# An expert loop written out: index columns read in place, gathers eight ahead, the weighting one step later

## Chip, cores and metric

One core of a Trainium2 chip runs the whole program. The metric is device time in microseconds (us), the median of three runs. Engines: PE (TensorE; its weight loads, "PEld", are listed apart), DVE (VectorE), ACT (ScalarE), POOL (GpSimd), SP (SyncE, which issues plain DMAs).

## The reference

Causal attention with a residual, then a mixture of experts with a residual, over 8 x 512 tokens of 256 channels. Only the second half is touched here; the batch is handled in slices of 512 tokens when ranks are counted, and each of 64 experts takes up to 128 tokens.

```
x = x + attention(layernorm(x))
logits = layernorm(x) @ router_weight;  probs = softmax(logits)
topw, topi = top_k(probs, 8);  topw = topw / topw.sum()
# per expert e of 64, at most CAP = 128 tokens:
h  = silu(xe @ gate[e]) * (xe @ up[e])        # 256 -> 96
ye = h @ down[e]                              # 96 -> 256
out[tok] += ye * weight;   x = x + out
```

## The kernel before

The program has two parts. `attention` computes everything up to the router for batch after batch. It leaves a table in HBM (`table_d`, one row of 256 normalised channels and 64 expert weights for each token), an accumulator `acc[0]` that holds the residual, a second one `acc[1]` of zeros, and the rank of each expert's tokens (`first`). `experts`, the only function that the change touches, does the rest:

- PE turns the ranks into two tables of indices with one matmul; DVE writes them to SBUF as `src_idx` (L1011, rows of `table_d` to gather) and `dst_idx` (L1012, rows of the accumulator to add to), 128 partitions by 64 experts.
- POOL issues two indirect DMAs for each expert: a gather of 128 table rows into one slot of `xe` (L972), and an add of 128 weighted rows `ys` to an accumulator (L983). Even experts add to `acc[0]`, odd ones to `acc[1]`, and an add waits until the one before it on the same accumulator has landed. The order is a gather for expert e + LEAD, then the add of expert e, with LEAD = 6 and RING = 8 slots, so seven gathers stand ahead of the first add.
- PE transposes the rows of e + 1 (`turn`, L1108), computes gate and up of e (L1120), then the projection of e - 1 (`ps_y`, L1129).
- ACT copies the transposed rows to SBUF (L1070) and takes tanh of the gate (L1077).
- DVE, for each expert: copies one index column to `gidx` for the gather of e + LEAD (L1017), two operations for the hidden layer (L1025, L1028), copies the expert weight out of `xe` (`wcol`, L1033), waits for the add of e - 4, copies one column to `sidx` (L1037), waits for the projection, and writes `ys` (L1041).
- SP loads the weights of expert e + 24 when the projection of e + 1 is done, and at the end brings both accumulators back to SBUF (L948, L951); DVE sums them (L1060), ACT stores the result.

POOL, DVE and ACT run this as a loop over eight experts (two for ACT) with the first and last steps written out; PE and SP are written out as a whole. In POOL's code each DMA is preceded by a `sem_inc` on a semaphore that nobody waits for, which carries the wait.

Of the kernel before, what the change touches and what calls it, by code (L numbers as in the profile page):

```python
# [18 lines left out]
ALU = mybir.AluOpType  # L19
# [857 lines left out]


def experts(nc, acc, table_d, first, wts, s_w, load_expert, out):
    RING = 8  # L880
    LEAD = 6
    with ExitStack() as ctx:
        def sb(name, shape, dt=F32):
            return ctx.enter_context(nc.sbuf_tensor(name, shape, dt))

        def sem(name):
            return ctx.enter_context(nc.semaphore(name))
# [4 lines left out]
        ident = sb("ident2", [P, P])  # L892
        src_idx = sb("src_idx", [P, E], I32)
        dst_idx = sb("dst_idx", [P, E], I32)
        gidx = sb("gidx", [P, RING], I32)
        sidx = sb("sidx", [P, RING], I32)
        xe = sb("xe", [P, RING, ROWW])
        xeT = sb("xeT", [P, 2, CC, CAP])
        th = sb("th", [I, 2, CAP])
        gated = sb("gated", [I, 2, CAP])  # L900
        hT = sb("hT", [I, 2, CAP])
        wcol = sb("wcol", [P, 2])
        ys = sb("ys", [P, 4, C])
        sums = room[:, :].rearrange("p (n b t c) -> p n b t c", n=2, b=B, t=4)

        ps_idx = ctx.enter_context(nc.psum_tensor("ps_idx", [P, 512], F32))
# [1 line left out]
        ps_h = [ctx.enter_context(nc.psum_tensor(f"ps_h{n}", [P, 512], F32)) for n in range(2)]  # L908
        ps_y = [ctx.enter_context(nc.psum_tensor(f"ps_y{n}", [P, 512], F32)) for n in range(2)]

        s_passed = sem("passed2")
# [4 lines left out]
        s_idx = sem("idx_ready")  # L916
        s_gi = sem("gather_idx_ready")
# [36 lines left out]
        @block.gpsimd  # L954
        def _(pool):
            pool.memset(ident[:, :], 0.0).then_inc(s_cf, 1)
            pool.memset(pick[:, :], 0.0).then_inc(s_cf, 1)
            pool.memset(spread[:, :], 0.0).then_inc(s_cf, 1)
            pool.wait_ge(s_cf, 3)
            pool.affine_select(out=ident[:, :], in_=ident[:, :], compare_op=ALU.not_equal, fill=1.0, base=0,  # L960
                               pattern=[[-1, P]], channel_multiplier=1).then_inc(s_cst, 1)
            for n in range(2):
                pool.wait_ge(s_cst, n + 1)
                half = pick[HALF * n:HALF * n + HALF, :]
                pool.affine_select(out=half, in_=half, compare_op=ALU.not_equal, fill=1.0, base=0,
                                   pattern=[[-1, E]], channel_multiplier=1).then_inc(s_cst, 1)

            def gather(e, k):

                pool.wait_ge(s_gi, e + 1)  # L970
                pool.sem_inc(s_passed, 1)
                pool.indirect_dma_start(out=xe[:, k, :], out_offset=None, in_=table_d,  # L972
                                        in_offset=bass.IndirectOffsetOnAxis(ap=gidx[:, k:k + 1], axis=0))\
                    .then_inc(s_xe[k], 16)

            def add(e, k):
                n = k % 2
                pool.wait_ge(s_ys, e + 1)

                if not (isinstance(e, int) and e < 2):  # L980
                    pool.wait_ge(s_sc[n], e * 8 - 8 * n)
                pool.sem_inc(s_passed, 1)
                pool.indirect_dma_start(out=acc[n], out_offset=bass.IndirectOffsetOnAxis(ap=sidx[:, k:k + 1], axis=0),  # L983
                                        in_=ys[:, k % 4, :], in_offset=None, bounds_check=N + CAP - 1,
                                        oob_is_err=True, compute_op=ALU.add).then_inc(s_sc[n], 16)

            for k in range(LEAD):
                gather(k, k)
            for k in range(RING):
                gather(k + LEAD, (k + LEAD) % RING)  # L990
                add(k, k)
            with pool.Fori(RING, E - 2 * RING + 1, RING) as e:
                for k in range(RING):
                    gather(e + (k + LEAD), (k + LEAD) % RING)
                    add(e + k, k)
            for k in range(RING):
                if k + LEAD < RING:
                    gather(E - RING + k + LEAD, k + LEAD)
                add(E - RING + k, k)
            pool.wait_ge(s_sc[0], 16 * E // 2)  # L1000
            pool.wait_ge(s_sc[1], 16 * E // 2)

        @block.vector
        def _(dve):
            dve.wait_ge(s_cst, 3)

            for n in range(2):
                dve.tensor_scalar(spread[HALF * n:HALF * n + HALF, HALF * n:HALF * n + HALF],
                                  first[HALF * n:HALF * n + HALF, :], float(N - T), None, ALU.add).then_inc(s_spr, 1)
            dve.wait_ge(s_idx_mm, 1)  # L1010
            dve.tensor_scalar(src_idx[:, :], ps_idx[:, 0:E], float(N - 1), None, ALU.min).then_inc(s_idx, 1)  # L1011
            dve.tensor_copy(dst_idx[:, :], ps_idx[:, 0:E]).then_inc(s_idx, 1)  # L1012
            dve.wait_ge(s_idx, 2)

            def index(e, k):

                dve.tensor_copy(gidx[:, k:k + 1], src_idx[:, bass.ds(e, 1)]).then_inc(s_gi, 1)  # L1017

            for k in range(LEAD):
                index(k, k)  # L1020

            def hidden(e, n):
# [8 lines left out]
            def weigh(e, k, first):  # L1031
                n = k % 2
                dve.tensor_copy(wcol[:, n:n + 1], xe[:, k, bass.ds(e + C, 1)]).then_inc(s_wc, 1)  # L1033
                if not first:

                    dve.wait_ge(s_sc[n], e * 8 - 8 * n - 16)
                dve.tensor_copy(sidx[:, k:k + 1], dst_idx[:, bass.ds(e, 1)]).then_inc(s_si, 1)  # L1037
                dve.wait_ge(s_wc, e + 1)
                dve.wait_ge(s_si, e + 1)
                dve.wait_ge(s_y_mm, e + 1)  # L1040
                dve.tensor_scalar(ys[:, k % 4, :], ps_y[n][:, 0:C], wcol[:, n:n + 1], 0.5, ALU.mult, ALU.mult)\  # L1041
                   .then_inc(s_ys, 1)

            def step(e, k, first=False, more=True):
                if more:

                    index(e + LEAD, (k + LEAD) % RING)
                hidden(e, k % 2)
                weigh(e, k, first)

            for k in range(RING):
                step(k, k, first=k < 4)
            with dve.Fori(RING, E - 2 * RING + 1, RING) as e:
                for k in range(RING):
                    step(e + k, k)
            for k in range(RING):
                step(E - RING + k, k, more=k + LEAD < RING)
            for b in range(B):
                dve.wait_ge(s_in[b], 32)
                dve.tensor_tensor(sums[:, 0, b, :, :], sums[:, 0, b, :, :], sums[:, 1, b, :, :], ALU.add)\  # L1060
                   .then_inc(s_res, 1)

        @block.scalar
        def _(act):
            def step(e, n):

                act.wait_ge(s_xT_mm, e + 1)
                if not (isinstance(e, int) and e < 2):
                    act.wait_ge(s_h_mm, e - 1)
                act.activation(xeT[:, n, :, :].rearrange("p a t -> p (a t)"), ps_x[n][:, 0:2 * CAP],  # L1070
                               ACT.Copy).then_inc(s_xT, 1)

            def squash(e, n):
                act.wait_ge(s_h_mm, e + 1)
                if not (isinstance(e, int) and e < 2):
                    act.wait_ge(s_ga, e - 1)
                act.activation(th[:, n, :], ps_h[n][0:I, 0:CAP], ACT.Tanh, scale=0.5).then_inc(s_th, 1)  # L1077

            step(0, 0)
            for e in range(2):  # L1080
                step(e + 1, (e + 1) % 2)
                squash(e, e)
            with act.Fori(2, E - 2, 2) as e:
                for n in range(2):
                    step(e + (n + 1), (n + 1) % 2)
                    squash(e + n, n)
            step(E - 1, 1)
            squash(E - 2, 0)
            squash(E - 1, 1)
# [100 lines left out]
```

## Time and profile before

| | us |
|---|---|
| median of three runs | 794.51 |
| lowest and highest | 791.91, 795.39 |
| profiled execution, its time | 796.91 |
| its span, first to last instruction | 795.2 |
| granted TensorE clock, mean over the span | 0.897 |
| POOL busy in the span | 350.7 (44%) |
| PE busy in the span | 582.1 (73%) |

Busy shares over the whole span mix attention with the expert part, so they say nothing of either; the stages are read apart. In a timeline a line has the start, the duration, the engine, the line and, in brackets, the engine's idle time just before and what the profile takes for its cause. For a wait on several semaphores that cause is the one that came last by the profile, and may be another.

### The profile page before, as it was taken

The numbers are of one execution on the slowest core, as the hardware profiler recorded it, in microseconds if no ns is written. First come the engines' busy times: TensorE is split into PE (matmuls) and PEld (weight loads), VectorE is DVE, ScalarE is ACT, GpSimd is POOL, SyncE is SP. The second block draws the span as 40 slices with busy tenths as digits, with TensorE's granted clock in tenths as the row PEclk, the third lists the DMA queues.
The fourth block names the chain that finished last, engine by engine and source line by source line (L and its number), as shares of the span: only waits on it lengthen the run. The fifth ranks groups of instructions, "written<-read, shape, count | busy, mean of one in ns | idle before, by whom it ended". The sixth has DMA issues, their size and how long they took to land. (4 is left out here: it accounts for less than half of the span.)

```text
span 795.2 us, 15056 instructions
## 1 busy us (share of the span) xinstructions
PE 582.1 (73%) x3810; PEld 340.1 (43%) x3810; DVE 502.8 (63%) x2127; ACT 363.3 (46%) x753; POOL 350.7 (44%) x537
## 2 busy tenths in 40 slices
PE   2488898999999997999999975633757675655400
PEld 1233344545545454455455432422546564444200
DVE  1487567778889896899899964663434343434222
ACT  2235675676686774776776763220212121221100
POOL 3514342252352432443433432004788888888700
PEclk9877899999999998999999997955998879999855
DMA  3436418228147164156273056511888888655599
GB/s 109 124 116 174 133 54 208 87 85 236 63 121 201 69 187 133 66 158 173 83 197 124 2 165 187 180 60 51 198 186 185 186 184 187 110 94 93 70 308 332
DMA packets 91300, 112.88 MB, mean 142 GB/s; under 512 B 9168, under 2 KB 85840, under 8 KB 88144
## 3 DMA queue, kind: packets, MB, share of 16 engines
q1 hardware_dynamic: 73888, 87.71, 37.8%
q0 software_dynamic: 12288, 18.88, 13.5%
q10 hardware_dynamic: 5040, 5.31, 1.9%
q8 instruction: 35, 0.57, 0.3%
q14 instruction: 49, 0.40, 0.2%
HBM read 72.42 MB, written 39.06 MB: 140 GB/s over the span
## 5 line engine op out<-in xcount | busy, mean ns | idle before, releaser
L858 DVE CUSTOM_DVE_ANT_0 junk<-ps_max,causal 128x512 bf16<-128x512 f32 (+3 forms) x512 | 226.1, 484 | 42.1 <-PE ps_max L683 35.8
L452 POOL TENSOR_SCALAR_AFFINE_SELECT pT<-pT 128x256 f32<-128x256 f32 (+1 forms) x320 | 117.0, 373 | 236.2 <-ACT pT L570 234.0
L570 ACT ACTIVATE pT<-ps_exp 128x512 f32<-128x512 f32 x320 | 180.1, 593 | 82.8 <-PE ps_exp L699 81.7
L683 PE MATMUL ps_max<-Ks,Qs 96*128 96x512 bf16 (+3 forms) x512 | 129.2, 317 | 15.8 <-DMA Qs<-parts_d 8.8
L699 PE MATMUL ps_exp<-Qs,Ks 99*128 99x512 bf16 (+3 forms) x512 | 125.8, 309 | 10.0 <-DMA Qs<-npT 8.9
L983 POOL DMA_INDIRECT acc_d<-ys,sidx x64 | 101.5, 1587 | 24.6 <-issue 17.8
L714 PE MATMUL ps_pv<-pT,Va 128*32 128x512 f32 (+3 forms) x1024 | 98.4, 457 | 2.6 <-ACT oT L504 2.6
L683 PEld LDWEIGHTS ps_max<-Ks,Qs 96*128 96x128 bf16 x512 | 44.2, 101 | 116.9 <-DVE rowmax L858 52.2
L1108 PE MATMUL ps_x<-ident,xe 128*128 128x128 f32 x128 | 33.2, 344 | 72.4 <-DMA xe<-table_d,gidx 66.7
L1070 ACT ACTIVATE xeT<-ps_x 128x256 f32<-128x256 f32 x64 | 24.6, 384 | 130.3 <-PE ps_x L1108 130.3
L972 POOL DMA_INDIRECT xe<-table_d,gidx x64 | 63.5, 992 | 22.1 <-issue 13.1
L1120 PE MATMUL ps_h<-xeT,expert_weights 128*96 128x128 f32 x512 | 73.1, 290 | 0.0
L1120 PEld LDWEIGHTS ps_h<-xeT,expert_weights 128*96 128x96 f32 x512 | 66.7, 179 | 0.1
L1037 DVE COPY sidx<-dst_idx 128x1 int32 (+1 forms) x64 | 9.8, 153 | 89.7 <-DMA acc_d<-ys,sidx 89.6
L1108 PEld LDWEIGHTS ps_x<-ident,xe 128*128 128x128 f32 x128 | 21.3, 207 | 95.6 <-DMA xe<-table_d,gidx 94.2
L699 PEld LDWEIGHTS ps_exp<-Qs,Ks 99*128 99x128 bf16 x512 | 44.7, 100 | 40.5 <-ACT pT L570 15.0
L601 PE MATMUL ps_job<-xnT,wqkv 128*128 128x512 f32 x128 | 61.3, 616 | 0.8 <-ACT xnT L518 0.8
L468 POOL TENSOR_TENSOR part<-rest,part 128x512 bf16<-128x512 f32 x32 | 37.0, 1158 | 40.0 <-ACT part L525 36.9
L836 DVE FIND_INDEX8 found<-count 128x8 uint32<-128x576 f32 x64 | 47.7, 750 | 0.0
L1041 DVE TENSOR_SCALAR ys<-ps_y,wcol 128x256 f32<-128x256 f32 x64 | 31.0, 484 | 23.9 <-PE ps_y L1129 19.9
L1129 PE MATMUL ps_y<-expert_weights,hT 96*128 96x256 f32 x128 | 42.9, 420 | 3.3 <-DVE hT L1028 3.0
L628 PE MATMUL ps_job<-wp,yT 128*128 128x256 f32 x128 | 34.3, 416 | 12.5 <-DVE x L789 12.1
(101 smaller groups left out, 799.7 us busy)
## 6 DMA issues: line engine op xcount, KB each, us to landing
parts_d<-part SPq DMA_DIRECT2D x96, 128.0 KB
weights_room<-acc_d SPq DMA_DIRECT2D x16, 512.0 KB, 10.5
Ks<-parts_d SPq DMA_DIRECT2D x16, 384.0 KB, 4.5
Qs<-parts_d SPq DMA_DIRECT2D x16, 384.0 KB, 5.3
expert_weights<-in_L_ffn_gate_proj_dram SPq DMA_DIRECT2D x64, 96.0 KB, 2.6
expert_weights<-in_L_ffn_up_proj_dram SPq DMA_DIRECT2D x64, 96.0 KB, 2.9
expert_weights<-in_L_ffn_down_proj_dram SPq DMA_DIRECT2D x64, 96.0 KB, 3.3
table_d<-row SPq DMA_DIRECT2D x8, 640.0 KB, 3.1
```

Source lines behind the costliest of these rows:

```text
L452: pool.affine_select(out=diag, in_=diag, compare_op=ALU.is_ge, fill=0.0, base=0, pattern=[[0, blocks], [1, P]], channel_multiplier=-1)\
L570: act.activation(dst, src, ACT.Exp, scale=SCALE).then_inc(s_exp, 1)
L601: mm = pe.matmul(ps_job[:, :], wqkv[:, a, c:c + P], xnT[:, a, :], start=(a == 0), stop=(a == CC - 1))
L683: mm = pe.matmul(ps_max[n % MBANKS][:, at:at + w], Qs[par][0:KROWS, h, P * qb:P * qb + P], Ks[par][0:KROWS, h, 0:w], start=True, stop=True)
L699: mm = pe.matmul(ps_exp[n % 2][:, at:at + w], Ks[par][0:MROWS, h, P * kb:P * kb + P], Qs[par][0:MROWS, h, P * kb:T], start=True, stop=True)
L714: mm = pe.matmul(ps_pv[32 * j:32 * j + 32, P * kb:T], Va[par][:, kb, h, :], pT[:, h % (2 * GH), at:at + T - P * kb], start=(kb == 0), stop ...
L836: dve.max_index(found[:, 8 * k:8 * k + 8], ranks[:, 8 * k:8 * k + 8], count[:, :]).then_inc(s_rk, 1)
L858: dve.tensor_tensor_reduce(junk[:, o:o + w], ps_max[n % MBANKS][:, at:at + w], causal[:, T - w:T], 1.0, 0.0, ALU.add, ALU.max, rowmax[:, q ...
L972: pool.indirect_dma_start(out=xe[:, k, :], out_offset=None, in_=table_d, in_offset=bass.IndirectOffsetOnAxis(ap=gidx[:, k:k + 1], axis=0))\
L983: pool.indirect_dma_start(out=acc[n], out_offset=bass.IndirectOffsetOnAxis(ap=sidx[:, k:k + 1], axis=0), in_=ys[:, k % 4, :], in_offset=No ...
L1108: mm = pe.transpose(ps_x[n][:, CAP * j:CAP * j + CAP], rows[:, j, :], ident[:, :])
L1120: mm = pe.matmul(ps_h[n][0:I, CAP * m:CAP * m + CAP], wts[:, at, 2 * I * m + I * j:2 * I * m + I * j + I], xeT[:, n, j, :], start=(j == 0) ...
```

## The change

All in `experts`. RING goes from 8 to 12 and LEAD from 6 to 8. The loops of POOL, DVE and ACT are replaced by the 64 steps written out, each wait with a constant. The index of a DMA is a column of `src_idx` or `dst_idx` itself; `gidx`, `sidx` and the copies into them go, with the semaphore instruction ahead of each DMA. A gather from the thirteenth on waits until PE and DVE have read what its slot held. DVE writes the weight column, now times 0.5, right after the hidden layer (four columns in turn), and weighs expert e - 1 after the hidden layer of e. POOL's last two waits for the adds go (SP has the same).

```diff
-    RING = 8
-    LEAD = 6
+    RING = 12
+    LEAD = 8
+    YRING = 4
...
-            def gather(e, k):
-                pool.wait_ge(s_gi, e + 1)
-                pool.sem_inc(s_passed, 1)
-                pool.indirect_dma_start(out=xe[:, k, :], out_offset=None, in_=table_d,
-                                        in_offset=bass.IndirectOffsetOnAxis(ap=gidx[:, k:k + 1], axis=0))\
-                    .then_inc(s_xe[k], 16)
+            def gather(e):
+                if e >= RING:
+                    pool.wait_ge(s_xT_mm, e - RING + 1)
+                    pool.wait_ge(s_wc, e - RING + 1)
+                pool.indirect_dma_start(out=xe[:, e % RING, :], out_offset=None, in_=table_d,
+                                        in_offset=bass.IndirectOffsetOnAxis(ap=src_idx[:, e:e + 1], axis=0))\
+                    .then_inc(s_xe[e % RING], 16)
...
-                if not (isinstance(e, int) and e < 2):
-                    pool.wait_ge(s_sc[n], e * 8 - 8 * n)
-                pool.sem_inc(s_passed, 1)
+                if e >= 2:
+                    pool.wait_ge(s_sc[n], 16 * (e // 2))
...
+            pool.wait_ge(s_src, 1)
+            for e in range(LEAD):
+                gather(e)
+            pool.wait_ge(s_si, 1)
+            for e in range(E):
+                if e + LEAD < E:
+                    gather(e + LEAD)
+                add(e)
...
-                dve.tensor_copy(gidx[:, k:k + 1], src_idx[:, bass.ds(e, 1)]).then_inc(s_gi, 1)
...
+                dve.tensor_scalar(wcol[:, e % 4:e % 4 + 1], xe[:, e % RING, C + e:C + e + 1], 0.5, None, ALU.mult)\
+                   .then_inc(s_wc, 1)
+
+            def weigh(e):
+                n = e % 2
+                if e >= YRING:
+                    dve.wait_ge(s_sc[n], 16 * ((e - YRING) // 2 + 1))
...
+            hidden(0)
+            for e in range(1, E):
+                hidden(e)
+                weigh(e - 1)
+            weigh(E - 1)
```

POOL at the start of the expert part, before: gathers (`xe`) and adds (`acc_d`), with the column tiles as their indices; "x7" is seven rows alike.

```order
L965 AFFINE_SELECT pick<-pick 64x64 x2
L972 DMA xe<-table_d,gidx 128x320 x7
L983 DMA acc_d<-ys,sidx 4224x256
L972 DMA xe<-table_d,gidx 128x320
L983 DMA acc_d<-ys,sidx 4224x256
```

And after:

```order
L962 AFFINE_SELECT pick<-pick 64x64 x2
L970 DMA xe<-table_d,src_idx 128x320 x9
L979 DMA acc_d<-ys,dst_idx 4224x256
L970 DMA xe<-table_d,src_idx 128x320
L979 DMA acc_d<-ys,dst_idx 4224x256
```

Nine gathers stand ahead of the first add, not seven. POOL at the end of the expert part, before:

```order
L992 COMPARE_AND_BRANCH
L972 DMA xe<-table_d,gidx 128x320
L983 DMA acc_d<-ys,sidx 4224x256
L972 DMA xe<-table_d,gidx 128x320
L983 DMA acc_d<-ys,sidx 4224x256 x7
```

And after:

```order
L970 DMA xe<-table_d,src_idx 128x320
L979 DMA acc_d<-ys,dst_idx 4224x256
L970 DMA xe<-table_d,src_idx 128x320
L979 DMA acc_d<-ys,dst_idx 4224x256
L970 DMA xe<-table_d,src_idx 128x320
L979 DMA acc_d<-ys,dst_idx 4224x256 x9
```

The row of adds that closes the part has grown from seven to nine. DVE in its first steps, with buffer numbers, before (`ps_h0` belongs to expert 0, `ps_h1` to expert 1):

```order
L1012 CAST dst_idx<-ps_idx 128x64
L1017 COPY gidx<-src_idx 128x1 x7
L1025 SCALAR_TENSOR_TENSOR gated<-th,ps_h0 96x128
L1028 TENSOR_TENSOR hT<-ps_h0,gated 96x128
L1033 COPY wcol<-xe 128x1
L1037 COPY sidx<-dst_idx 128x1
L1041 TENSOR_SCALAR ys<-ps_y0,wcol 128x256
L1017 COPY gidx<-src_idx 128x1
L1025 SCALAR_TENSOR_TENSOR gated<-th,ps_h1 96x128
```

And after:

```order
L1001 CAST dst_idx<-ps_idx 128x64
L1006 SCALAR_TENSOR_TENSOR gated<-th,ps_h0 96x128
L1009 TENSOR_TENSOR hT<-ps_h0,gated 96x128
L1011 TENSOR_SCALAR wcol<-xe 128x1
L1006 SCALAR_TENSOR_TENSOR gated<-th,ps_h1 96x128
L1009 TENSOR_TENSOR hT<-ps_h1,gated 96x128
L1011 TENSOR_SCALAR wcol<-xe 128x1
L1021 TENSOR_SCALAR ys<-ps_y0,wcol 128x256
```

The index copies are gone and the hidden layer of expert 1 now stands ahead of the weighting of expert 0.

## Rows read from the trace of the kernel before

**Rows 1.** Stretches view: busy time by stage; columns named in the first line.

```profile
core 0: us, PE busy (x) PEld busy (x) DVE busy (x) ACT busy (x) POOL busy (x), PEclk, DMA share, GB/s
547.10:558.40 11.30, 7.30 (x35) 6.50 (x36) 1.84 (x10) 2.36 (x7) 6.95 (x7) 0.58 0.38 109
558.40:742.30 183.90, 115.79 (x711) 91.57 (x711) 74.28 (x355) 38.78 (x118) 148.76 (x115) 0.94 0.75 156
742.30:756.00 13.70, 4.24 (x24) 2.82 (x24) 3.07 (x14) 0.93 (x3) 9.33 (x6) 0.70 0.51 59
756.00:795.20 39.20, 0.00 (x0) 0.00 (x0) 9.80 (x8) 0.00 (x0) 0.00 (x0) 0.50 0.97 325
```

**Rows 2.** Grouped lines of the expert part: busy us, mean ns | idle us before, releasers.

```profile
L983 POOL DMA_INDIRECT acc_d<-ys,sidx x64 | 101.5, 1587 | 24.6 <-issue 17.8 <-DVE gidx L1017 3.8 <-DVE ys L1041 3.0
L972 POOL DMA_INDIRECT xe<-table_d,gidx x64 | 63.5, 992 | 22.1 <-issue 13.1 <-DVE gidx L1017 6.8 <-DMA acc_d<-ys,sidx 2.1
...
L1037 DVE COPY sidx<-dst_idx 128x1 int32 (+1 forms) x64 | 9.8, 153 | 89.7 <-DMA acc_d<-ys,sidx 89.6
...
L1017 DVE COPY gidx<-src_idx 128x1 int32 (+1 forms) x64 | 8.8, 145 | 0.3
```

**Rows 3.** POOL timeline, middle: start us, us, line, op [idle before <-releaser].

```profile
640.18 0.99 POOL L972 DMA_INDIRECT xe<-table_d,gidx  x1 [0.30 <-issue]
641.48 1.59 POOL L983 DMA_INDIRECT acc_d<-ys,sidx  x1 [0.30 <-issue]
```

**Rows 4.** POOL timeline, start of the expert part.

```profile
542.64 0.20 POOL L956 MEMSET ident<- 128x128 f32 x1 [23.01 <-POOLq L107]
542.79 0.15 POOL L957 MEMSET pick<- 128x64 f32 x1
...
547.13 1.25 POOL L972 DMA_INDIRECT xe<-table_d,gidx  x1 [2.85 <-DVE gidx L1017]
554.95 0.95 POOL L972 DMA_INDIRECT xe<-table_d,gidx  x1 [0.30 <-issue]
558.50 1.61 POOL L983 DMA_INDIRECT acc_d<-ys,sidx  x1 [2.60 <-DVE gidx L1017]
```

**Rows 5.** POOL timeline, end of the expert part.

```profile
739.13 0.99 POOL L972 DMA_INDIRECT xe<-table_d,gidx  x1 [0.30 <-issue]
740.43 1.59 POOL L983 DMA_INDIRECT acc_d<-ys,sidx  x1 [0.31 <-issue]
742.32 1.57 POOL L983 DMA_INDIRECT acc_d<-ys,sidx  x1 [0.30 <-issue]
745.02 1.55 POOL L983 DMA_INDIRECT acc_d<-ys,sidx  x1 [1.12 <-DVE ys L1041]
...
749.67 1.55 POOL L983 DMA_INDIRECT acc_d<-ys,sidx  x1 [1.05 <-DVE ys L1041]
...
754.41 1.55 POOL L983 DMA_INDIRECT acc_d<-ys,sidx  x1 [1.24 <-issue]
```

**Rows 6.** Waits of the expert part: us in total, times, longest us.

```profile
PEld ps_x L1108 <- DMA xe<-table_d,gidx: 94.2, 54, 5.0
```

**Rows 7.** VectorE timeline (DVE), end of the middle.

```profile
739.04 0.14 DVE L1033 COPY wcol<-xe 128x1 f32<-128x1 f32 x1
741.07 0.15 DVE L1037 COPY sidx<-dst_idx 128x1 int32<-128x1 int32 x1 [1.88 <-DMA acc_d<-ys,sidx]
```

**Rows 8.** VectorE timeline, start of the expert part.

```profile
545.56 0.23 DVE L1011 TENSOR_SCALAR src_idx<-ps_idx 128x64 int32<-128x64 f32 x1 [0.84 <-PE ps_idx L1098]
...
545.95 0.52 DVE L1017 COPY gidx<-src_idx 128x1 int32<-128x1 int32 x7
...
557.04 0.48 DVE L1041 TENSOR_SCALAR ys<-ps_y,wcol 128x256 f32<-128x256 f32 x1 [1.91 <-PE ps_y L1129]
```

**Rows 9.** Landing of adds (line L983): 640 to 680 us, then 680 to 740.

```profile
DMA to landing us min/median/max: 3.8/4.5/5.2
...
DMA to landing us min/median/max: 3.7/3.8/3.9
```

More of the change, by code:

```diff
@@ L894, in experts @@
         dst_idx = sb("dst_idx", [P, E], I32)
-        gidx = sb("gidx", [P, RING], I32)
-        sidx = sb("sidx", [P, RING], I32)
         xe = sb("xe", [P, RING, ROWW])
@@ L901, in experts @@
         hT = sb("hT", [I, 2, CAP])
-        wcol = sb("wcol", [P, 2])
-        ys = sb("ys", [P, 4, C])
+        wcol = sb("wcol", [P, 4])
+        ys = sb("ys", [P, YRING, C])
         sums = room[:, :].rearrange("p (n b t c) -> p n b t c", n=2, b=B, t=4)
@@ L909, in experts @@
         ps_y = [ctx.enter_context(nc.psum_tensor(f"ps_y{n}", [P, 512], F32)) for n in range(2)]
-        s_passed = sem("passed2")
         s_cst = sem("consts2_ready")
@@ L915, in experts @@
         s_idx_mm = sem("idx_in_psum")
-        s_idx = sem("idx_ready")
-        s_gi = sem("gather_idx_ready")
+        s_src = sem("gather_idx_ready")
         s_si = sem("scatter_idx_ready")
@@ L966, in _ @@
                                    pattern=[[-1, E]], channel_multiplier=1).then_inc(s_cst, 1)
-            def gather(e, k):
-                pool.wait_ge(s_gi, e + 1)
-                pool.sem_inc(s_passed, 1)
-                pool.indirect_dma_start(out=xe[:, k, :], out_offset=None, in_=table_d,
-                                        in_offset=bass.IndirectOffsetOnAxis(ap=gidx[:, k:k + 1], axis=0))\
-                    .then_inc(s_xe[k], 16)
-            def add(e, k):
-                n = k % 2
-                pool.wait_ge(s_ys, e + 1)
-                if not (isinstance(e, int) and e < 2):
-                    pool.wait_ge(s_sc[n], e * 8 - 8 * n)
-                pool.sem_inc(s_passed, 1)
-                pool.indirect_dma_start(out=acc[n], out_offset=bass.IndirectOffsetOnAxis(ap=sidx[:, k:k + 1], axis=0),
-                                        in_=ys[:, k % 4, :], in_offset=None, bounds_check=N + CAP - 1,
-                                        oob_is_err=True, compute_op=ALU.add).then_inc(s_sc[n], 16)
@@ L987, in _ @@
[L987 to L999, printed above, removed]
@@ L1000, in _ @@
-            pool.wait_ge(s_sc[0], 16 * E // 2)
-            pool.wait_ge(s_sc[1], 16 * E // 2)
+            def gather(e):
[5 more added lines that the diff above has]
+                    .then_inc(s_xe[e % RING], 16)
@@ new lines, in add @@
+            def add(e):
+                n = e % 2
+                pool.wait_ge(s_ys, e + 1)
+                if e >= 2:
+                    pool.wait_ge(s_sc[n], 16 * (e // 2))
+                pool.indirect_dma_start(out=acc[n], out_offset=bass.IndirectOffsetOnAxis(ap=dst_idx[:, e:e + 1], axis=0),
+                                        in_=ys[:, e % YRING, :], in_offset=None, bounds_check=N + CAP - 1,
+                                        oob_is_err=True, compute_op=ALU.add).then_inc(s_sc[n], 16)
@@ L1010, in _, with hidden @@
             dve.wait_ge(s_idx_mm, 1)
[L1011 to L1015, printed above, removed]
-                dve.tensor_copy(gidx[:, k:k + 1], src_idx[:, bass.ds(e, 1)]).then_inc(s_gi, 1)
-            for k in range(LEAD):
-                index(k, k)
-            def hidden(e, n):
+            dve.tensor_scalar(src_idx[:, :], ps_idx[:, 0:E], float(N - 1), None, ALU.min).then_inc(s_src, 1)
+            dve.tensor_copy(dst_idx[:, :], ps_idx[:, 0:E]).then_inc(s_si, 1)
+            def hidden(e):
+                n = e % 2
                 dve.wait_ge(s_th, e + 1)
@@ L1029, in hidden @@
                    .then_inc(s_hT, 1)
[L1031 to L1037, printed above, removed]
+                dve.tensor_scalar(wcol[:, e % 4:e % 4 + 1], xe[:, e % RING, C + e:C + e + 1], 0.5, None, ALU.mult)\
+                   .then_inc(s_wc, 1)
+            def weigh(e):
+                n = e % 2
+                if e >= YRING:
+                    dve.wait_ge(s_sc[n], 16 * ((e - YRING) // 2 + 1))
                 dve.wait_ge(s_wc, e + 1)
-                dve.wait_ge(s_si, e + 1)
                 dve.wait_ge(s_y_mm, e + 1)
-                dve.tensor_scalar(ys[:, k % 4, :], ps_y[n][:, 0:C], wcol[:, n:n + 1], 0.5, ALU.mult, ALU.mult)\
+                dve.tensor_scalar(ys[:, e % YRING, :], ps_y[n][:, 0:C], wcol[:, e % 4:e % 4 + 1], None, ALU.mult)\
                    .then_inc(s_ys, 1)
[L1044 to L1057, printed above, removed]
+            hidden(0)
[3 more added lines that the diff above has]
+            weigh(E - 1)
             for b in range(B):
@@ L1064, in _, with step, squash @@
         def _(act):
-            def step(e, n):
+            def step(e):
                 act.wait_ge(s_xT_mm, e + 1)
-                if not (isinstance(e, int) and e < 2):
+                if e >= 2:
                     act.wait_ge(s_h_mm, e - 1)
-                act.activation(xeT[:, n, :, :].rearrange("p a t -> p (a t)"), ps_x[n][:, 0:2 * CAP],
+                act.activation(xeT[:, e % 2, :, :].rearrange("p a t -> p (a t)"), ps_x[e % 2][:, 0:2 * CAP],
                                ACT.Copy).then_inc(s_xT, 1)
-            def squash(e, n):
+            def squash(e):
                 act.wait_ge(s_h_mm, e + 1)
-                if not (isinstance(e, int) and e < 2):
+                if e >= 2:
                     act.wait_ge(s_ga, e - 1)
[L1077 to L1089, printed above, removed]
+                act.activation(th[:, e % 2, :], ps_h[e % 2][0:I, 0:CAP], ACT.Tanh, scale=0.5).then_inc(s_th, 1)
+            step(0)
+            for e in range(E):
+                if e + 1 < E:
+                    step(e + 1)
+                squash(e)
             for b in range(B):
```

## The prediction

> **What bounds the kernel now.** I first cut the span into stages [rows 1]. The change touches only the expert part, from 547 to 756 us; attention before it and the closing sum after 756 us (39 us in which the DMA share is 0.97) keep their instructions. In the long middle stage, 558.4 to 742.3 us, POOL is busy 148.8 of 183.9 us and every other engine less. The grouped lines [rows 2] say what POOL does: 64 gathers of 0.992 us and 64 adds of 1.587 us, 165.0 us together. The timeline of POOL [rows 3] shows why that is the bound although POOL is not busy all the time: a gather, 0.30 us, an add, 0.30 us, and so on. One expert is 0.99 + 0.30 + 1.59 + 0.30 = 3.18 to 3.19 us, and from the first add at 558.50 [rows 4] to add 57 at 740.43 [rows 5] there are 57 steps in 181.93 us, 3.192 us each. So no step there is longer than the bare pair with its two gaps: data never comes late to POOL in the middle. PE's weight loads wait 94.2 us for gathered rows and VectorE's copy of the add indices waits 89.6 us for adds [rows 2, 6], but these are engines waiting for POOL.
>
> So the expert part is: POOL's first gather at 547.13, its last add at 754.41 [rows 4, 5], and between them 165 us of transfers, 127 gaps of 0.30 us (38.1 us), and what is over. What is over stands at the two ends. At the start POOL stands 2.60 us before the first add, 2.30 over a gap [rows 4]. At the end the last adds follow without gathers: from 742.32 to 754.41 five adds and their gaps take 12.1 us, where 5 x 1.89 = 9.5 would do [rows 5].
>
> **What the change does to the middle.** It removes, for each expert, VectorE's two index copies (0.145 and 0.153 us, [rows 2]) with the waits on them, and in front of each POOL transfer a semaphore instruction that also counts, with the loop's register arithmetic (plain waits stay). VectorE sits idle 1.88 us per step before the index copy [rows 7], so its 0.3 us a step are off the path and I cost them at nothing; POOL's 3.19 us hide them, and were POOL so fast that VectorE had no idle time left, their going would be worth 0.3 us a step. The semaphore and register instructions on POOL are what could matter, for they stand between the transfers that set the pace. But the gap is 0.30 us in the seven gathers at the start (one such instruction before each), 0.30 before an add (one more, which sets a register), and 0.30 in the loop, where registers are computed besides [rows 3, 4, 5]. An instruction more or less of this kind is worth at most the 0.01 us by which these gaps differ, 128 x 0.01 = 1.3 us in all. The bound on the other side is that the whole gap goes: two fills on POOL follow each other with none, the second at 542.79 before the first, from 542.64, has run its 0.20 [rows 4], and 127 x 0.30 would be 38 us. I take zero, as the rows of the same instruction are nearer than those of a fill.
>
> Reading an index column out of a 64-column tile rather than an 8-column one leaves a transfer's 128 indices as they are; the eight columns in use give the same 0.99 us. Zero, with 0.04 us a gather (0.99 against 0.95 at the start, [rows 2, 4]) as the bound either way, 64 x 0.04 = 2.6 us.
>
> The change adds waits: a gather from the thirteenth on waits until PE has turned, and VectorE has taken the weight from, the rows that lay in its slot twelve experts ago. Queued behind it on POOL are an add and everything after. Gather e+8 stands right behind add e-1, which needed VectorE's weighted rows of e-1; those come after the weight column of e, so the two waits, for e-4, are over long before. Zero.
>
> VectorE weighs a step later: the hidden layer of e+1 comes ahead of the weighting of e. In the middle this lets PE run on while VectorE waits for a slot; adds are ready earlier than POOL takes them anyway, zero.
>
> **The start.** POOL may start when the source indices are there, without the seven copies. They are ready at 545.56 + 0.23 = 545.79; the first copy starts at 545.95 and takes 0.15, to 546.10 [rows 2, 8]. That is 0.32 us earlier, so the first gather starts near 546.8. Nine gathers now stand ahead of the first add, not seven: by 1.55 us for the first and 1.25 us for each other [rows 4] they are through, with the gap, at 546.8 + 1.55 + 8 x 1.25 = 558.35. The first weighted rows were ready at 557.04 + 0.48 = 557.52 and their add started 0.98 later [rows 4, 8]. Their weighting now follows the hidden layer of expert 1, which starts when PE has gate and up of expert 1, ahead of the projection of expert 0 that the weighting waits for anyway; I estimate 0.1 us for what is left of it after that. And all of it comes 0.32 us earlier, so add 0 could start near 558.3. The two coincide: POOL's 2.60 us of standing are filled with the two extra gathers. Before the change add 0 started at 558.50 with two gathers fewer behind it; a gather with its gap is 1.29 us, so POOL is 2 x 1.29 + 0.15 = 2.7 us ahead.
>
> **The end.** Those two gathers no longer separate the last adds: the closing row has nine adds, not seven. Adds without gathers do not run at POOL's own 1.59 + 0.30 = 1.89 us, since each waits for the one before the last to land in the same accumulator. The starts 740.43, 745.02, 749.67 and 754.41 are 4.59, 4.65 and 4.74 apart, 2.33 us an add [rows 5]. Two more such adds cost 2 x (2.33 - 1.89) = 0.9 us. **Sum:** -2.7 + 0.9 = -1.8 us; counted forward, add 55 starts at 558.35 + 55 x 3.192 = 733.9 and add 63, four pairs on, at 733.9 + 4 x 4.66 = 752.5, 1.9 us ahead of 754.41, and I take that. What follows (loads of the sums, 39 us) moves along unchanged. The profiled execution took 796.91 us, so 795.0; it lies 2.4 us above the median of the three runs, 794.51, and against that the forecast is 792.6. Bounds of the zeros on the near side: 1.3 us of register work and 2.6 us either way for the transfers themselves, 788.7 to 795.2.
>
> **Rivals.**
> *The gaps shrink.* If the semaphore instruction ahead of each transfer, which every one of them has, holds the next transfer back, half of each gap may go: 127 x 0.15 = 19 us, 773.5. For it: no row shows a gap without that instruction. Against it: the gap does not grow with more instructions.
>
> *VectorE's copies slow POOL's transfers.* In the start, with VectorE idle, a gather took 0.95 us, later 0.99; an add at the end 1.55, before that 1.59 [rows 2, 4, 5]. If the copies were behind it and all went, 64 x 0.04 + 55 x 0.04 = 4.8 us more would be won, 787.8; one of three small VectorE operations a step stays, so this is its most. Against it: the gather at 739.13 took 0.99 although VectorE did nothing from 739.18 to 741.07 [rows 5, 7]. The rule behind this rival is in the Trainium skill, "SBUF — State Buffer", section "Who interferes with whom": copies and tensor_scalar on VectorE can take a port pair that it shares with GpSimd, which is then held up for the whole instruction; by that rule the sum would be -6.7 in place of -1.9, and the row of 739.13 does not bear it out.
>
> *Adds land too late (slower).* PE and VectorE are freed to run further ahead, and each expert that PE finishes lets SyncE load another expert's weights. An add lands 4.5 us after its start in the median while weights stream, 5.2 at most, and 3.8 once they are in [rows 9]. A pair of steps has 6.38 us; from landing to the next start on the same accumulator go 4.65 - 3.8 = 0.85. So POOL waits from a landing of 5.5 us on. If denser weights add to the worst landing what they add now to the median, 0.7, it is 5.9 and each pair is 0.37 longer; over the 20 pairs of the 40 experts whose weights are still to come that is 7.4 us, 800.0, slower than before. Against it: the bytes are the same, and POOL's pace still limits how fast experts finish.
>
> *The lead of eight is not used.* If add 0 comes no sooner after nine gathers than after seven, say because VectorE's new order delays the first weighting by the 2.6 us of two gathers, only the 0.32 us of the first gather is left, and the longer end costs 0.9: 795.1.
>
> **How the numbers follow.** Forecast 0.73; gaps shrink 0.08; copies slow POOL 0.06; landings 0.08; lead not used 0.05. A measurement of this kernel can tell about 0.5%, 4 us, from no change. Below 790.5 lie the first two rivals, with 0.02 of the forecast where its zeros turn out as gains: 0.16. Above 798.5 only the landings: 0.08. Same: 0.76. The range leaves out the shrinking gaps and the late landings, 0.16: from 787.5, the port rival, to 796.5, where the forecast's upper bound and a lead that is not used have room for a us of scatter in the median.
>
> **What would show it.** Right: POOL's gaps still 0.30, its transfers 0.99 and 1.59, 3.19 us an expert; nine gathers in a row and an add right behind; nine adds in a row at the end, 4.65 a pair; the last add near 752.5. Wrong: gaps under 0.25 between transfers; gathers at 0.95 throughout; POOL waiting for an earlier add in the middle, with landings over 5.5; any gap of several us in the programs that are now written out.

## The result and the profile after

| | before | after |
|---|---|---|
| median of 15 runs, us | 794.33 | 790.97 |
| lowest and highest, us | 791.21, 798.3 | 789.05, 793.32 |
| ratio, 95% interval | | 0.9965 (0.9952 to 0.9978) |
| profiled execution, time and span, us | 796.91, 795.2 | 790.06, 788.0 |

By the ratio the kernel is 0.35% faster, 2.8 us (1.7 to 3.8). The forecast was 1.9 us. Both are under the 4 us that the prediction took as the least to be told from no change, and a second comparison, below, does not exclude no change.

The spans of the two profiled executions are 7.2 us apart, but 4.65 of that lies ahead of the change: POOL's first fill of the expert part, at 542.64 us before [rows 4], is at 537.99 now, after the same attention. Another 0.56 us lie behind the last add (40.23 us to the end of the span, before 40.79; in the runs below 39.9 to 41.1). So the expert part is counted from that fill to the last add. The middle and the closing row of adds, cut as in [rows 1] (each engine's busy time and count in its order, then TensorE's granted clock, DMA share, GB/s):

```profile
core 0: us, PE busy (x) PEld busy (x) DVE busy (x) ACT busy (x) POOL busy (x), PEclk, DMA share, GB/s
552.90:730.90 178.00, 105.94 (x696) 89.06 (x694) 58.84 (x231) 38.15 (x116) 143.33 (x111) 0.99 0.75 159
730.90:749.40 18.50, 5.51 (x26) 3.52 (x26) 4.04 (x14) 0.93 (x3) 12.44 (x8) 0.64 0.50 58
```

POOL is busy 143.3 of 178.0 us in the middle, as before 148.8 of 183.9. The middle has four transfers fewer (111, not 115): two of its gathers now stand ahead of the first add, and two of its adds in the closing row, which has eight transfers in place of six. The start, in POOL's timeline, answers to [rows 4]:

```profile
537.99 0.20 POOL L953 MEMSET ident<- 128x128 f32 x1 [23.01 <-POOLq L107]
...
541.44 1.25 POOL L970 DMA_INDIRECT xe<-table_d,src_idx  x1 [1.82 <-DVE src_idx L1000]
...
553.00 1.61 POOL L979 DMA_INDIRECT acc_d<-ys,dst_idx  x1 [0.30 <-issue]
...
560.22 1.59 POOL L979 DMA_INDIRECT acc_d<-ys,dst_idx  x1 [1.12 <-DVE ys L1021]
```

Between 541.44 and 553.00 stand eight more gathers, 0.30 us apart, and the first add starts 0.30 us behind the last of them; the 2.60 us in which POOL stood are gone. The first gather comes 3.45 us after the fill (541.44 - 537.99), before 4.49. At 560.22 stands something new: add 2 waits 1.12 us. The profile names VectorE, but add 2 also waits for add 0. VectorE wrote the first weighted rows at 550.38 and those of expert 2 at 553.50, long before; the landing of the one add at 553.00 stands under them:

```profile
550.38 0.47 DVE L1021 TENSOR_SCALAR ys<-ps_y,wcol 128x256 f32<-128x256 f32 x1
...
553.50 0.47 DVE L1021 TENSOR_SCALAR ys<-ps_y,wcol 128x256 f32<-128x256 f32 x1
```

```profile
DMA to landing us min/median/max: 6.3/6.3/6.3
```

So add 0 landed at 559.3, and the 0.9 us to the next start on that accumulator is the usual one. The middle of POOL's timeline answers to [rows 3]:

```profile
644.96 0.99 POOL L970 DMA_INDIRECT xe<-table_d,src_idx  x1 [0.30 <-issue]
646.25 1.59 POOL L979 DMA_INDIRECT acc_d<-ys,dst_idx  x1 [0.30 <-issue]
```

And its end, the closing row of adds, to [rows 5]:

```profile
729.12 1.59 POOL L979 DMA_INDIRECT acc_d<-ys,dst_idx  x1 [0.30 <-issue]
...
733.75 1.55 POOL L979 DMA_INDIRECT acc_d<-ys,dst_idx  x1 [1.17 <-DVE ys L1021]
...
738.36 1.55 POOL L979 DMA_INDIRECT acc_d<-ys,dst_idx  x1 [1.20 <-DVE ys L1021]
...
742.95 1.55 POOL L979 DMA_INDIRECT acc_d<-ys,dst_idx  x1 [1.11 <-DVE ys L1021]
...
747.77 1.55 POOL L979 DMA_INDIRECT acc_d<-ys,dst_idx  x1 [1.08 <-DMA acc_d<-ys,dst_idx]
```

An expert still takes 0.99 + 0.30 + 1.59 + 0.30 us. The adds at 729.12, 733.75, 738.36, 742.95 and 747.77 are 4.63, 4.61, 4.59 and 4.82 apart, the chain of [rows 5] with one pair more. From fill to last add the part takes 209.78 us (747.77 - 537.99), before 211.77 (754.41 - 542.64): 1.99 us less. The grouped lines, as [rows 2]:

```profile
L979 POOL DMA_INDIRECT acc_d<-ys,dst_idx x64 | 101.4, 1585 | 24.1 <-issue 17.7 <-DVE ys L1021 5.3 <-DMA acc_d<-ys,dst_idx 1.1
...
L970 POOL DMA_INDIRECT xe<-table_d,src_idx x64 | 63.2, 987 | 21.0 <-issue 7.9 <-DVE ys L1021 6.4 <-DVE wcol L1011 4.9
L1021 DVE TENSOR_SCALAR ys<-ps_y,wcol 128x256 f32<-128x256 f32 x64 | 30.9, 483 | 123.8 <-DMA acc_d<-ys,dst_idx 123.8
...
L1073 PEld LDWEIGHTS ps_x<-ident,xe 128*128 128x128 f32 x128 | 24.3, 198 | 10.6 <-DMA xe<-table_d,src_idx 7.6 <-issue 0.2
```

What POOL does is as long as it was (0.987 and 1.585 us). Those who wait for it have changed places: PE's weight loads wait 7.6 us for gathered rows, not 94.2 [rows 6], and VectorE, now ahead, waits 123.8 us for adds to free its slots, not 89.6. POOL's own pace, 3.19 us an expert before and after, shows that this waiting is not on the path in the middle.

### The profile page after: what moved, and what is told of

It reads as the page before. It is cut to its first block and busy times, and to the rows that moved or that the text cites. A ratio compares the mean times of both kernels' runs of the same rounds, so it can differ in the third digit from the quotient of the medians.

```text
span 788.0 us, 14381 instructions
## 1 busy us (share of the span) xinstructions
PE 571.1 (72%) x3810; PEld 338.0 (43%) x3810; DVE 488.5 (62%) x1999; ACT 363.0 (46%) x753; POOL 349.5 (44%) x537
## 5 line engine op out<-in xcount | busy, mean ns | idle before, releaser
L979 POOL DMA_INDIRECT acc_d<-ys,dst_idx x64 | 101.4, 1585 | 24.1 <-issue 17.7
L1021 DVE TENSOR_SCALAR ys<-ps_y,wcol 128x256 f32<-128x256 f32 x64 | 30.9, 483 | 123.8 <-DMA acc_d<-ys,dst_idx 123.8
L1094 PE MATMUL ps_y<-expert_weights,hT 96*128 96x256 f32 x128 | 45.5, 438 | 74.8 <-DVE hT L1009 74.8
L970 POOL DMA_INDIRECT xe<-table_d,src_idx x64 | 63.2, 987 | 21.0 <-issue 7.9
L1085 PE MATMUL ps_h<-xeT,expert_weights 128*96 128x128 f32 x512 | 68.1, 277 | 0.0
L1085 PEld LDWEIGHTS ps_h<-xeT,expert_weights 128*96 128x96 f32 x512 | 61.4, 167 | 0.1
L1094 PEld LDWEIGHTS ps_y<-expert_weights,hT 96*128 96x128 f32 x128 | 19.5, 192 | 87.9 <-DVE hT L1009 87.9
L858 DVE DVE_READ_ACCUMULATOR2_ANT rowmax<- 128x1 f32 x512 | 42.0, 82 | 0.0
L773 DVE TENSOR_TENSOR rest<-ps_job,part 128x512 f32<-128x512 f32 x32 | 22.1, 691 | 28.9 <-ACT part L522 24.9
```

The costliest lines, as they stand in the source:

```text
L858: dve.tensor_tensor_reduce(junk[:, o:o + w], ps_max[n % MBANKS][:, at:at + w], causal[:, T - w:T], 1.0, 0.0, ALU.add, ALU.max, rowmax[:, q ...
L970: pool.indirect_dma_start(out=xe[:, e % RING, :], out_offset=None, in_=table_d, in_offset=bass.IndirectOffsetOnAxis(ap=src_idx[:, e:e + 1] ...
L1085: mm = pe.matmul(ps_h[n][0:I, CAP * m:CAP * m + CAP], wts[:, at, 2 * I * m + I * j:2 * I * m + I * j + I], xeT[:, n, j, :], start=(j == 0) ...
L1094: pe.matmul(ps_y[n][:, 0:C], hT[:, n, :], wts[0:I, e % WRING, 4 * I:WROW], start=True, stop=True)\
```

## The experiments

All times below are counted from POOL's first fill of the expert part (the memset of `ident`) to the start of add 63, in each kernel's profiled execution; "before" is 211.77, "after" 209.78. The lines shown are those of POOL's timeline, with the fill first and the last add last.

### The kernel before, again

No edit.

> The kernel before, profiled once more, to see how much of the 4.65 us by which POOL's first fill of the expert part came earlier (542.64 before, 537.99 after) is scatter of the attention part, which the change does not touch. Scatter: the first fill moves by some us from execution to execution, while the time from that fill to the last add stays at 211.8 us within 0.5. Rival (the written-out programs shorten the attention part too): the first fill is at 542 to 543 us again.

```profile
543.07 0.20 POOL L956 MEMSET ident<- 128x128 f32 x1 [23.00 <-POOLq L107]
...
754.60 1.55 POOL L983 DMA_INDIRECT acc_d<-ys,sidx  x1 [1.23 <-issue]
```

211.53 us from fill to last add, the first gather (547.55) 4.48 after the fill: both as before. The fill alone does not settle scatter, 543.07 being near 542.64; that took the other kernels, whose attention is the same. The fills lie at 541.11 to 544.40 in this kernel and the two variants made from it, and at 537.99 to 545.05 in the changed kernel and its variants, so they scatter by up to 7 us; a small shift between the two groups is not excluded. The part counted from the fill repeats within 0.3 us. The comparisons below rest on it, one profiled execution each, since the ratios of most of them do not exclude no change.

### The lead back at six

```diff
-    LEAD = 8
+    LEAD = 6
```

> The changed kernel with the lead back at six, the ring still twelve. By the sum of the prediction: seven gathers, then POOL stands about 2 us before the first add, and the closing row has seven adds; two gathers more in the middle cost 2.6, two fewer chained adds give back 0.9, and the wait of 0.8 us at add 2 may go: 0.9 to 1.7 us over the changed kernel, 792 to 793. Rival (the gain has nothing to do with the lead): within 0.3 us of the changed kernel's stretch from the first fill to the last add, 209.8 us.

```profile
544.00 0.20 POOL L953 MEMSET ident<- 128x128 f32 x1 [23.00 <-POOLq L107]
...
557.80 1.61 POOL L979 DMA_INDIRECT acc_d<-ys,dst_idx  x1 [1.59 <-DVE ys L1021]
...
568.67 1.58 POOL L979 DMA_INDIRECT acc_d<-ys,dst_idx  x1 [1.59 <-DMA acc_d<-ys,dst_idx]
...
754.86 1.55 POOL L979 DMA_INDIRECT acc_d<-ys,dst_idx  x1 [1.01 <-DMA acc_d<-ys,dst_idx]
```

210.86 us, 1.08 over the changed kernel, 793.41 us in the median, a ratio to before of 0.9985 (0.9960 to 1.0010). POOL stands 1.59 us before add 0 where the changed kernel gathers. The wait for landings did not go; it moved to add 3 and grew to 1.59. So the lead is worth some 1.1 us net, of which 0.47 is the longer wait. That these waits are for landings shows across the runs: in the start, landings of 5.7 (falling lead), 5.8 (lead of twelve), 6.1 (loops kept), 6.2 (semaphore instruction), 6.3 (changed kernel) and 6.8 us (here, add 1) go with waits of 0.50, 0.57, 0.93, 0.98, 1.12 and 1.59 two adds later, and landings of 5.5 us and less with none over 0.36, which is where the prediction had put the limit.

### A lead of twelve

```diff
-    RING = 12
-    LEAD = 8
+    RING = 16
+    LEAD = 12
```

> The changed kernel with a lead of twelve and sixteen slots. By the sum: POOL is already busy up to the first add at a lead of eight, so four more gathers ahead win nothing (4 x 1.25 us later, 4 x 1.29 us fewer behind) and the closing row grows by four adds of 0.44 us over POOL's own pace: 1.6 us slower than the changed kernel, first fill to last add 211.4 us. Rival (more lead, more speed): 1 us or more under 209.8.

```profile
540.12 0.20 POOL L953 MEMSET ident<- 128x128 f32 x1 [23.01 <-POOLq L107]
...
566.79 1.59 POOL L979 DMA_INDIRECT acc_d<-ys,dst_idx  x1 [0.57 <-DVE ys L1021]
...
750.88 1.55 POOL L979 DMA_INDIRECT acc_d<-ys,dst_idx  x1 [1.03 <-issue]
```

210.76 us, 1.0 slower than with eight (median 793.2, ratio 0.9993, 0.9968 to 1.0018). Four gathers more stand ahead of add 0, as many fewer behind, and the closing row is four adds longer; of the 1.6 expected, 0.55 is missing because add 2 waited 0.57 and not 1.12, which is within what this wait scatters (0.41 to 1.12, below). More lead is not more speed: it is worth something only until the first weighted rows are there.

### The semaphore instruction back

```diff
+        s_passed = sem("passed2")
...
+                pool.wait_ge(s_src, 1)
+                pool.sem_inc(s_passed, 1)
                 pool.indirect_dma_start(out=xe[:, e % RING, :], out_offset=None, in_=table_d,
...
+                pool.sem_inc(s_passed, 1)
                 pool.indirect_dma_start(out=acc[n], out_offset=bass.IndirectOffsetOnAxis(ap=dst_idx[:, e:e + 1], axis=0),
...
-            pool.wait_ge(s_src, 1)
```

> The changed kernel with the counting semaphore instruction put back ahead of every gather and every add, nothing else. Theory (it costs nothing between transfers, but holds back the preparing of the very first one): gaps of 0.30 us as before, the first gather 0.7 us later after the fill (4.2 us in place of 3.45), first fill to last add 210.5 us. Rival (semaphore instructions cost time at each transfer): gaps over 0.30, at 0.01 us each 1.3 us more over the 127 gaps.

```profile
539.44 0.20 POOL L954 MEMSET ident<- 128x128 f32 x1 [23.01 <-POOLq L107]
...
543.61 1.25 POOL L973 DMA_INDIRECT xe<-table_d,src_idx  x1 [2.54 <-issue]
...
749.92 1.55 POOL L983 DMA_INDIRECT acc_d<-ys,dst_idx  x1 [1.17 <-issue]
```

VectorE writes the source indices, first in the changed kernel, then here:

```profile
540.90 0.22 DVE L1000 TENSOR_SCALAR src_idx<-ps_idx 128x64 int32<-128x64 f32 x1 [0.84 <-PE ps_idx L1063]
```

```profile
542.36 0.23 DVE L1003 TENSOR_SCALAR src_idx<-ps_idx 128x64 int32<-128x64 f32 x1 [0.84 <-PE ps_idx L1066]
```

The first gather starts 4.17 us after the fill, 0.72 later than without, and the part takes 210.48 us, 0.70 more; the gaps stay 0.30. Median 793.4, ratio 0.9986 (0.9960 to 1.0011). So the instruction costs nothing between transfers and 0.7 us once. With the wait on the gather itself, the first gather starts 0.32 us after the indices are written (540.90 + 0.22 = 541.12, the gather at 541.44); with the semaphore instruction carrying the wait it starts 1.02 us after (542.59, 543.61). A reading that fits both is that POOL turns to a transfer only when the wait ahead of it is over, and that later transfers are prepared while the one ahead runs; no run shows the preparing itself.

### VectorE weighs at once

```diff
-            hidden(0)
-            for e in range(1, E):
-                hidden(e)
-                weigh(e - 1)
-            weigh(E - 1)
+            for e in range(E):
+                hidden(e)
+                weigh(e)
```

> The changed kernel with VectorE's old order: it weighs expert e before the hidden layer of e+1. Theory (POOL sets the pace and never waits for weighted rows in the middle): 3.19 us an expert as before, first fill to last add 209.8 us within 0.5. Rival (the later weighting is where the gain is): POOL waits for weighted rows, 1 us or more over 209.8.

```profile
541.30 0.20 POOL L953 MEMSET ident<- 128x128 f32 x1 [23.01 <-POOLq L107]
...
562.69 1.59 POOL L979 DMA_INDIRECT acc_d<-ys,dst_idx  x1 [0.30 <-issue]
...
750.38 1.55 POOL L979 DMA_INDIRECT acc_d<-ys,dst_idx  x1 [1.05 <-DMA acc_d<-ys,dst_idx]
```

209.08 us, 0.7 less than the changed kernel, because add 2, at 562.69, did not wait: add 0 landed 5.2 us after its start, not 6.3. Median 791.54, ratio 0.9974 (0.9954 to 0.9994). The later weighting wins nothing; if it does anything it costs these 0.7 us. For it: of the seven executions of written-out kernels with all weights and a lead of eight or more, the two with the old order (this one and the gathers held back late, below) show no wait at add 2 beyond the gap, and the five with the new order do, 0.41 to 1.12 us. Against it: with the old order in loops (below) add 2 waited too, 0.93. How the order would do it, say by letting the first experts finish and so the first weights be called sooner, was not tested.

### No late weights

```diff
             for e in range(WRING, E):
-                sp.wait_ge(s_y_mm, e - WRING + 1)
-                load_expert(sp, e)
+                pass
...
-                pe.wait_ge(s_w[at], 48 * (e // WRING + 1))
+                pe.wait_ge(s_w[at], 48)
```

> The changed kernel without the 120 loads of the weights of experts 24 to 63, which then use those of other experts; this takes all weight traffic out of the middle. Theory (POOL's own time is the bound, weight traffic costs only the wait at add 2, where add 0 lands 6.3 us after its start): adds land in 3.8 to 4.0 us, the wait at add 2 of 0.8 us goes, the pace stays 3.19 us; first fill to last add 209.0 us. Rival (landings under load set the pace): under 205 us.

The loads of experts 24 to 63 are left out, and these experts then use the weights of others. The stretch 580 to 680 us, columns as in the stages above, then POOL:

```profile
580.00:680.00 100.00, 60.00 (x374) 50.23 (x375) 32.32 (x128) 20.38 (x62) 80.79 (x64) 0.97 0.55 93
```

```profile
541.73 0.20 POOL L952 MEMSET ident<- 128x128 f32 x1 [23.01 <-POOLq L107]
...
563.14 1.59 POOL L978 DMA_INDIRECT acc_d<-ys,dst_idx  x1 [0.30 <-issue]
...
750.97 1.55 POOL L978 DMA_INDIRECT acc_d<-ys,dst_idx  x1 [1.19 <-DMA acc_d<-ys,dst_idx]
```

The DMA share falls to 0.55 (0.81 with the weights, in the same stretch of the changed kernel), adds land in 3.8 us in the median (4.2 with them), and POOL is busy 80.79 us of the hundred, with them 80.81. The part takes 209.24 us: what goes is the wait at add 2, as add 0 now lands in 3.9 us. Median 791.99, ratio 0.9990 (0.9969 to 1.0010). Even without these loads the pace is POOL's own, so in the changed kernel the landing rival has only the start; in other runs single adds in the middle wait up to 0.22 us over a gap (add 30 in the next run).

### The lead falls to four

```diff
+    HOLD = (36, 41, 46, 51)
+    GATHERS, g = {}, LEAD
+    for e in range(E):
+        if e not in HOLD and g < E:
+            GATHERS[e] = (g,)
+            g += 1
...
-                if e + LEAD < E:
-                    gather(e + LEAD)
+                for g in GATHERS.get(e, ()):
+                    gather(g)
                 add(e)
```

> The changed kernel, but steps 36, 41, 46 and 51 issue no gather, so that the lead of eight falls to four and the closing row has five adds, not nine. Theory (an add without a gather costs more than POOL's own time only where adds follow each other, as each then waits for the one before the last to land): four chained adds fewer, 4 x 0.44 = 1.8 us less than the changed kernel, first fill to last add 208.0 us, 789.2 us. Rival (with a lead of four the rows come too late for PE): POOL waits for weighted rows in the last ten steps, no gain or a loss of up to 3 us.

```profile
539.22 0.20 POOL L959 MEMSET ident<- 128x128 f32 x1 [23.00 <-POOLq L107]
...
669.11 1.58 POOL L985 DMA_INDIRECT acc_d<-ys,dst_idx  x1 [1.33 <-DVE wcol L1017]
...
744.12 1.55 POOL L985 DMA_INDIRECT acc_d<-ys,dst_idx  x1 [1.74 <-DVE ys L1027]
...
748.76 1.55 POOL L985 DMA_INDIRECT acc_d<-ys,dst_idx  x1 [1.23 <-DMA acc_d<-ys,dst_idx]
```

209.54 us, 0.24 less than the changed kernel, not 1.8; median 793.57, ratio 1.0012 (0.9987 to 1.0036). Two of the waits eat most of it: 1.33 us at the first step without a gather, add 36, while weights still stream, and 1.74 at add 61, where an add chained to the one before the last has 1.0 to 1.3 elsewhere. From add 36 on a pair also takes 3.20 to 3.21 us, not 3.19, as each gather takes 1.02 (see the end), some 0.4 us in all; and add 2 waited only 0.50 here, which hides 0.6 us of the loss. Add 61 waited for its weighted rows, written from 742.87 to 743.34: with a lead of four the last rows come too late. At add 36 the rows had long been there (661.6) and add 34, on the same accumulator, landed at 667.5; the usual 0.9 after that is 668.4, and what held POOL until 669.11 stays open.

### Loops kept, lead of eight

```diff
-    RING = 8
-    LEAD = 6
+    RING = 16
+    LEAD = 8
```

> The kernel before, loops and index copies as they were, with a lead of eight and sixteen slots (steps of the loops sixteen long). By the sum: first gather 4.49 us after the first fill as before, nine gathers and the first add right behind, the closing row nine adds: 1.5 us less than before, or 0.7 if add 2 waits 0.8 us as in the changed kernel; first fill to last add 210.3 to 211.1 us against 211.8. Rival (the written-out programs and indices in place carry the gain): no change, 211.8 us.

```profile
544.40 0.20 POOL L956 MEMSET ident<- 128x128 f32 x1 [22.99 <-POOLq L107]
...
567.46 1.59 POOL L983 DMA_INDIRECT acc_d<-ys,sidx  x1 [0.93 <-DVE gidx L1017]
...
755.77 1.55 POOL L983 DMA_INDIRECT acc_d<-ys,sidx  x1 [1.69 <-issue]
```

211.37 us, 0.2 to 0.4 less than the two executions of the kernel before, where 0.7 to 1.5 was expected: add 2 waits 0.93 and the last add 1.69. Median 792.9, ratio 0.9989 (0.9963 to 1.0014). The longer lead alone is nearly all given back at both ends. It is worth less here than the 1.1 us by which the changed kernel lost with a lead of six; both differences hold waits for landings that scatter.

### The changed kernel again

No edit.

> The changed kernel once more, beside the two below. If the profiled expert part carries the whole gain (2.0 us from the first fill to the last add, and 0 to 0.6 us after it), 2.0 to 2.6 us under before, a ratio of 0.9967 to 0.9975, and 209.8 us from the first fill to the last add, while the fill itself lies anywhere from 538 to 544 us. Rival (the attention part is shorter too): a ratio of 0.993 or less and the fill at 538 us again.

```profile
560.85 1.59 POOL L979 DMA_INDIRECT acc_d<-ys,dst_idx  x1 [0.41 <-DVE ys L1021]
...
564.64 1.58 POOL L979 DMA_INDIRECT acc_d<-ys,dst_idx  x1 [0.91 <-DVE ys L1021]
```

209.69 us (the fill at 539.34 this time, add 63 at 749.03), the first gather again 3.45 after the fill and the first add 11.56 after that. The waits in the start have moved: add 2 waits 0.41 and add 3 0.91, together 0.7 us over two gaps where the first execution lost 0.82 at add 2. Median 792.16, a ratio of 0.9977 (0.9951 to 1.0002) beside the 0.9965 of the result. The measured gain is 1.8 and 2.8 us in the two comparisons, the traced one 2.0.

### Gathers held back late

The edit of the lead that falls, with other steps, and VectorE's old order as in the run that weighs at once:

```diff
+    HOLD = (47, 51, 55)
...
-                weigh(e - 1)
+                weigh(e)
```

> The changed kernel with VectorE's old order, in which add 2 did not wait, and with no gather in steps 47, 51 and 55, when all weights are in, so that the lead falls to five and the closing row has six adds, not nine. Theory: 209.1 us of the kernel with the old order less three chained adds of 0.44 us: 207.8 us from the first fill to the last add, and no wait over 0.36 us at the steps without a gather, as adds then land in 3.8 us. Rival (five is too few, as four was): POOL waits for weighted rows in the closing row, 208.5 us or more.

```profile
545.05 0.20 POOL L959 MEMSET ident<- 128x128 f32 x1 [23.00 <-POOLq L107]
...
708.66 1.57 POOL L985 DMA_INDIRECT acc_d<-ys,dst_idx  x1 [0.30 <-DVE wcol L1017]
710.53 1.03 POOL L976 DMA_INDIRECT xe<-table_d,src_idx  x1 [0.30 <-issue]
...
752.53 1.55 POOL L985 DMA_INDIRECT acc_d<-ys,dst_idx  x1 [0.31 <-issue]
```

207.48 us, 4.3 less than before and 2.3 less than the changed kernel, of which 0.7 is the start (add 2 does not wait, 0.30) and 1.6 what follows from three chained adds fewer. Steps 47, 51 and 55 issue no gather, so two adds stand in a row there; the first such pair, at 706.76 and 708.66, runs at POOL's own pace, 0.30 us apart. In the closing row six adds are left. Median 790.36, ratio 0.9949 (0.9924 to 0.9973): faster than both kernels by the trace; against the changed one, whose ratio in the same comparison was 0.9977, the intervals overlap. This execution also had the latest fill, 545.05, which is why its span, 793.6 us, says nothing.

### Written out, nothing else

The loops of POOL, DVE and ACT in the kernel before become plain ranges (VectorE's is shown):

```diff
-            with dve.Fori(RING, E - 2 * RING + 1, RING) as e:
+            for e in range(RING, E - RING, RING):
...
```

> The kernel before with its loops written out, nothing else: lead of six, copies and semaphore instructions as they were. Theory (written-out programs win nothing by themselves): gaps of 0.30 us, 211.5 to 211.8 us from the first fill to the last add, no change against before. Rival (register arithmetic and branches cost time on the path): 211 us or less.

```profile
541.11 0.20 POOL L956 MEMSET ident<- 128x128 f32 x1 [23.00 <-POOLq L107]
...
545.60 1.25 POOL L972 DMA_INDIRECT xe<-table_d,gidx  x1 [2.86 <-DVE gidx L1017]
...
556.98 1.61 POOL L983 DMA_INDIRECT acc_d<-ys,sidx  x1 [2.62 <-DVE gidx L1017]
...
752.67 1.55 POOL L983 DMA_INDIRECT acc_d<-ys,sidx  x1 [1.21 <-issue]
```

211.56 us, first gather at 4.49, a stand of 2.62 before add 0: all as before, median 795.11, ratio 1.0006 (0.9982 to 1.0030). Writing the loops out does nothing to the time by itself.

## Why the prediction came out as it did

The size held: 1.9 us forecast, 1.99 in the profiled execution from fill to last add, 2.8 (1.7 to 3.8) and 1.8 (-0.2 to 3.9) by the ratios. Not each step did.

**The middle** was costed at zero and is zero: gaps of 0.30, transfers of 0.99 and 1.59. Neither the loops (written out alone) nor the semaphore instruction (put back) changed it. That settles the rival of the shrinking gaps: the changed kernel's gathers at the start have no semaphore instruction between them and stand 0.30 apart. The rival of VectorE's copies falls with the grouped line: two of VectorE's three small operations are gone and the mean gather went from 0.992 to 0.987 us, the mean add from 1.587 to 1.585, when the rival wanted 0.04 each. By the rule of the Trainium skill behind it ("SBUF — State Buffer", "Who interferes with whom") copies that meet its conditions could have held POOL up; no row here shows that these did.

**The start.** The length from first gather to first add was worked out as 11.55 us (546.8 to 558.35) and measured 11.56. The step that failed is the first gather itself: the copies alone were counted, 0.32 us, where it came 1.04 us earlier. The rest, 0.72, is the semaphore instruction in front of the first gather, which the prediction bounded by 0.01 us from the gaps. Those gaps are between transfers and say nothing of a first one, which no transfer precedes. The other half of the step, that the first weighted rows would come just in time, 0.98 us before add 0, was nearer in one execution than in the other, without effect on either: they were written 2.15 us before it (550.85), and 1.11 us before it in the repeat. POOL's nine gathers alone set the start.

**Add 2.** The landing rival was given 0.08 for a wait in each pair while weights stream. It came true in the start alone: add 0 lands at 6.3 us, over the 5.5 us worked out, and add 2 waits 0.82 us over a gap. The forecast had put all waits for landings in the start at zero. Without the late weights add 0 lands in 3.9 us and the wait is gone. Its size scatters: 0.41, with 0.91 at add 3, in the repeat, and 0.50 in the kernel whose lead falls, which starts alike. The missed 0.72 and the missed 0.82 have opposite signs and cancel; that the sum came so near is luck.

**The end** was 2 x 0.44 = 0.9 us and came out so: from add 55 at 729.12 to add 63 at 747.77 are 18.65 us, where the forecast had four pairs of 4.66, 18.64. Time was left in this row: three chained adds fewer took off 1.6 us (207.48 against the 209.08 of the kernel with VectorE's old order).

**The lead that is not used** did not happen: add 0 follows the ninth gather at once.

## What to carry to other kernels

Where one engine set the pace without waiting for anybody, as POOL here, work taken off the others was worth nothing in the middle, and the prefetch distance was worth only the time in which that engine stood at the start; past that it moved work to the end. Look at what follows the last prefetch: here a row of adds bound to each other, shortened by leaving out gathers in late steps, where adds had landed in time. And for a change of some 0.3%, count the part that changed from an event inside the trace; the part ahead of it, the same in all kernels here, moved by up to 7 us between executions.

## What was not expected

- With the wait on the indirect transfer itself, the first gather started 0.32 us after the indices were ready; behind a semaphore instruction that waits it was 1.02 us (4.17 against 3.45 us after the fill).
- A gather's time on POOL depends on what POOL ran before: 0.95 us after a gather, 0.99 in the alternation with adds, and 1.01 to 1.03 from the first place where two adds stand in a row to the end of the part (from 671.00 on in the kernel whose lead falls, from 710.53 on with late holds). Why is not shown.
